# Attention's GpSimd queue: the low part of a head's weights made after the next head's first normalising instead of before it

## The chip, the cores and the metric

The kernel runs on one NeuronCore of a Trainium2 chip. The metric is the device time of one execution in microseconds (us). Engines are named as in the profile: PE is TensorE (PEld its weight loads), DVE is VectorE, ACT is ScalarE, POOL is GpSimd, SP is SyncE, which issues the DMAs used here.

## The reference, cut to what matters

One layer on a 4 x 256 x 256 input: a Mamba block with a residual and a LayerNorm, then an attention block and a mixture of experts, again with a LayerNorm. The change is in the attention, which is, for 16 heads of 128:

```python
q = einsum('bsh,dh->bsd', x, q_w).reshape(b, s, NH, QHD)[..., :NOPE]
scores = jnp.where(causal, einsum('bqnd,bknd->bnqk', q, k) * scale, -1000000000.0)
p = jax.nn.softmax(scores, axis=-1)
attn = einsum('bnqk,bknd->bqnd', p, v).reshape(b, s, NH * VD)
attn_out = einsum('bsd,hd->bsh', attn, o_w)
hid = hidden_states + attn_out
```

## The kernel before, in words

**Precision by parts.** A float32 operand is held as a high part, rounded by ACT, and a low part, the rest. A product is three matmuls (high by high, low by high, high by low: `three_passes`, L1032; `joined_passes`, L1041, puts two of them into one). So each weight slot needs its high part from ACT (`pack` in `scalar`, L1369) and its low part from POOL (`pack` in `gpsimd`, L1155).

**Stages.** The Mamba block takes about the first 270 us, attention lies between 270 and 547 us, the experts fill the rest. Attention works in four groups `g` of four heads `j`; a `step(g, j)` handles one head, and each head has four batch entries, `b` 0 to 3. An entry is counted by `n = 16 g + 4 j + b`. Groups 1 and 2 run in a hardware loop (`Fori`) on each engine, groups 0 and 3 are written out.

**One batch entry on its way.** PE makes the scores (`scores`, L1206); DVE takes the row maxima (`maxes`, L1475); ACT takes the exponentials and their sums (`exps`, L1380); DVE takes reciprocals of the sums (`one_over`, L1492, semaphore `rs_done`); POOL multiplies the rows by them in two instructions (`normalize`, L1160, semaphore `norm_done`); PE transposes three blocks (`turn`, L1218, which waits for `norm_done`); ACT and DVE take the high and low part of the transposed block (`high_p`, `low_p`), PE multiplies it by the values (`weigh`, L1230) and ACT and DVE split the result (`high_o`, `low_o`).

**The order is written by hand, in one list for each engine.** PE's list for one head `j` (L1296 to L1348) is, in short: `fill(0)`, scores of entry 2, **turn of entry 0**, `fill(1)`, scores of entry 3, **turn of entry 1**, weigh 0, `fill(2)`, weigh 1, `fill(3)`, **turn 2**, **turn 3**, `fill(4)`, weigh 2, scores of the next head's entry 0, weigh 3, scores of the next head's entry 1, `fill(5)`. A `fill` is a piece of the projections (queries, keys, values) for the next head. After the fourth head of groups 0, 1 and 2 PE runs `outputs(g)` (L1242): eight token tiles, each with three passes for four heads, 96 matmuls in all, which need the output weights of all four slots, in the columns 768 to 1024. In group 3 the last head has no fills, and the output projection is mixed into its step (`early_output`, L1255, and `last_pair`, L1262).

**POOL's list** for one head (`step` in `gpsimd`, L1166) is: normalise entries 1, 2 and 3 of this head, make the low part of weight slot `j`, normalise entry 0 of the next head. In a row it reads: entry 0, entry 1, entry 2, entry 3, pack, entry 0 of the next head, entry 1, and so on. A pack covers 128 x 1024 elements in groups 0 to 2 and 128 x 256 (`OUT_COLS`) in group 3. For the last head of all, only entry 1 is normalised on POOL and nothing follows the pack.

**Who waits for a pack.** Each pack raises `w_done`. On PE, `fill(0)` waits for the packs up to the next head's slot, made a group earlier; `fill(4)` of heads 2 and 3 for that of head 1 in this group; `outputs(g)` waits at its start for the pack of the group's last head; and `early_output(0)` for the pack of group 3's third head:

```python
        def outputs(g):
            pe.wait_ge(w_done, g * GH + 2 * GH)
```

On SP, the load of the next weights into the same raw slot waits for it (L1143, and L1152 for the first expert weights). A pack itself waits for ACT's high part (`wh_done`).

**The queues.** POOL executes its list strictly in the order written, and so do the others. DVE's list puts `one_over` of the next head's entries 0 and 1 at the end of a head's step (L1595, L1596); after a group's fourth head `fill(5)` stands in front of them, and `add_output` (L1517), which adds the output tiles to `hid`, behind them.

Of the kernel before, what the change touches and what calls it, by code (L numbers as in the profile page):

```python
# [30 lines left out]
GH = 4  # L31
# [1017 lines left out]
def attention_block(nc, ctx, d, keep, ps, space, rows):  # L1049
# [104 lines left out]
    def gpsimd(pool):  # L1154
        def pack(k, j, cols):  # L1155
            pool.wait_ge(wh_done, k + 1)
            nc.gpsimd.tensor_tensor(w[1][:, j, cols], raw[:, j, cols], w[0][:, j, cols].bitcast(F32),  # L1157
                                    ALU.subtract).then_inc(w_done, 1)

        def normalize(n, b):  # L1160
            pool.wait_ge(rs_done, n + 1)
            for t, cols, count in ((0, slice(0, P), P), (1, slice(P, 3 * P), 2 * P)):
                nc.gpsimd.tensor_tensor(p[:, b, cols], p[:, b, cols], rs[:, b, t:t + 1].to_broadcast([P, count]),  # L1163
                                        ALU.mult).then_inc(norm_done, 1)

        def step(g, j, cols):  # L1166
            n = g * (GH * BATCH) + j * BATCH
            last = isinstance(g, int) and g == LAST and j == GH - 1
            for b in range(1, 2 if last else BATCH):
                normalize(n + b, b)  # L1170
            pack(g * GH + (GH + j), j, cols)
            if not last:
                normalize(n + BATCH, 0)

        normalize(0, 0)
        for j in range(GH):
            step(0, j, slice(0, PACK))
        with pool.Fori(1, LAST) as g:
            for j in range(GH):
                step(g, j, slice(0, PACK))  # L1180
        for j in range(GH):
            step(LAST, j, OUT_COLS)
# [431 lines left out]
    def scores_over(engine):  # L1614
        engine.wait_ge(s_ready, NH * BATCH)

    return (sync, gpsimd, tensor, scalar, vector), (late_output, last_high, last_sum, summed, scores_over)


# [680 lines left out]
```

## Time and profile before

| What | Value |
|---|---|
| Median of 3 runs | 772.72 us |
| Lowest and highest run | 771.75 and 774.58 us |
| Span of the profiled execution, first to last instruction | 770.4 us |
| Mean granted clock of TensorE | 0.989 of full speed |
| PE busy | 733.2 us, 95% of the span |
| POOL busy | 343.4 us, 45% of the span |
| DVE and ACT busy | 568.5 us (74%) and 458.4 us (60%) |

The profiled execution's own time is given by its span; the median of the runs is 2.3 us above it, which is what lies before the first and after the last instruction and the scatter between executions. Times in the rows below are counted from the start of the span. In a timeline row the first number is the start and the second the duration, both in us; the brackets at the end give the idle time of that engine just before and the instruction that ended it. Rows with "x4" stand for instructions that follow one another without a gap: a POOL row of four L1163 instructions is the normalising of two batch entries.

### The profile page before, as it was taken

What the parts mean: (1) busy time and instruction counts of PE and PEld (TensorE: products, weight loads), DVE (VectorE), ACT (ScalarE), POOL (GpSimd) and SP (SyncE); (2) the same over time, 40 slices, a digit from 0 to 9 for tenths busy, and PEclk for the clock granted to TensorE, in tenths of its full rate; (3) what the DMA queues carried; (4) which work ended last, traced back from release to release, by engine and by line L of the source; (5) the groups of instructions that cost most, each with busy time, mean ns of one, the idle gap of its engine ahead of it and who ended that gap; (6) DMA issues with size and microseconds to landing.
All of it is one profiled execution on the core that took longest, in us unless ns stands there. A gap on an engine that the chain in (4) does not pass through costs nothing.

```text
span 770.4 us, 12306 instructions
## 1 busy us (share of the span) xinstructions
PE 733.2 (95%) x4036; PEld 572.4 (74%) x4036; DVE 568.5 (74%) x1222; ACT 458.4 (60%) x1022; POOL 343.4 (45%) x305
## 2 busy tenths in 40 slices
PE   7996899999989999999999999998999999999996
PEld 3443455455546888898889989987879888888986
DVE  3689999998899678847884876677665655647376
ACT  4699869777765467727763675475753433425153
POOL 1006989999779733513432443132334222313130
PEclk9998999999999999999999999999999999999999
DMA  8022433433221200000010110000318551515101
GB/s 326 17 76 80 111 111 96 127 102 108 68 88 57 81 29 29 29 28 29 29 56 0 45 37 28 22 22 27 117 32 226 143 159 48 162 50 169 48 0 55
DMA packets 25212, 59.02 MB, mean 77 GB/s; under 512 B 3616, under 2 KB 5152, under 8 KB 25040
## 3 DMA queue, kind: packets, MB, share of 16 engines
q1 hardware_dynamic: 25024, 58.21, 25.0%
q8 instruction: 23, 0.38, 0.2%
q10 hardware_dynamic: 144, 0.26, 0.1%
q14 instruction: 21, 0.17, 0.1%
HBM read 57.21 MB, written 1.25 MB: 76 GB/s over the span
## 4 chain that ended last, share of the span: by engine, by line
PE 52%; issue 18%; DVE 13%; POOL 11%; ACT 5%; DMA 0%; DVEq 0%; POOLq 0%; SPq 0%; ACTq 0%
PE ps L1036 11%; PE ps L1038 10%; PE ps L1037 10%; PE ps L551 8%; POOL a_p L1163 4%; POOL m_ring L408 3%; PE ps L500 3%; DVE m_ring L905 3%; POOL a_wl L1157 3%; PE ps L456 2%; PE ps L509 2%; PE ps L1226 2%; PE ps L555 2%; DVE e_aw L2080 1%; DVE e_sg L2072 1%
## 5 line engine op out<-in xcount | busy, mean ns | idle before, releaser
L1163 POOL TENSOR_TENSOR a_p<-a_p,a_rs 128x128 f32<-128x128 f32 x124 | 58.9, 507 | 166.4 <-DVE a_rs L1494 166.4
L551 PE MATMUL ps<-m_ring,ident 128*128 128x512 f32 x256 | 120.5, 598 | 5.5 <-POOL m_ring L408 5.4
L1733 POOL TENSOR_TENSOR e_wl<-raw,e_wh 128x512 fp32r<-128x512 f32 (+1 forms) x55 | 57.4, 1053 | 150.8 <-ACT e_wh L1873 78.2
L408 POOL TENSOR_TENSOR m_ring<-m_ring,m_c_sb 128x1024 f32<-128x1024 f32 x40 | 94.3, 2365 | 15.2 <-DVE m_ring L905 13.8
L400 POOL TENSOR_TENSOR m_ring<-m_du,m_b_sb 128x1024 f32<-128x1024 f32 x31 | 73.4, 2366 | 59.9 <-DVE m_ring L892 59.9
L551 PEld LDWEIGHTS ps<-m_ring,ident 128*128 128x128 f32 x256 | 46.8, 190 | 49.7 <-issue 37.0
L1383 ACT ACTIVATE a_p<-a_p,a_nmax 128x128 f32<-128x128 f32 (+1 forms) x128 | 57.0, 447 | 37.4 <-DVE a_nmax L1487 37.1
L1036 PE MATMUL ps<-a_rowsh,e_wh 128*128 128x512 f32 x200 | 78.2, 391 | 0.0
L1037 PE MATMUL ps<-a_rowsl,e_wh 128*128 128x512 f32 x200 | 77.9, 389 | 0.0
L1038 PE MATMUL ps<-a_rowsh,e_wl 128*128 128x512 f32 x200 | 77.9, 389 | 0.0
L905 DVE TENSOR_TENSOR_SCAN m_ring<-m_first,ps 128x1024 f32<-128x1024 f32 x32 | 72.8, 2276 | 6.6 <-ACT ps L754 4.4
L905 DVE TENSOR_TENSOR_SCAN m_ring<-ps,m_ring 128x1024 f32<-128x1024 f32 x32 | 72.7, 2273 | 0.1
L1918 ACT ACTIVATE e_sg<-ps 128x512 f32<-128x512 f32 x50 | 29.2, 588 | 67.5 <-PE ps L1038 67.5
L754 ACT ACTIVATE ps<-m_delta,m_negA 128x510 f32<-128x510 f32 x64 | 41.5, 680 | 35.4 <-DVE m_ring L905 35.4
L1922 ACT ACTIVATE e_ah<-e_aw 128x512 fp32r<-128x512 f32 x50 | 31.5, 630 | 46.0 <-DVE e_aw L2080 40.4
L1036 PE MATMUL ps<-e_wh,e_ah 128*128 128x256 f32 x200 | 56.0, 280 | 1.7 <-DVE hid L2091 1.7
L1037 PE MATMUL ps<-e_wl,e_ah 128*128 128x256 f32 x200 | 55.5, 277 | 0.0
L1038 PE MATMUL ps<-e_wh,e_al 128*128 128x256 f32 x200 | 55.5, 277 | 0.0
L2072 DVE TENSOR_TENSOR e_sg<-e_sg,ps 128x512 f32<-128x512 f32 x44 | 30.2, 687 | 31.1 <-PE ps L1038 23.6
L1036 PE MATMUL ps<-a_rowsh,a_wh 128*128 128x512 f32 x128 | 52.2, 407 | 0.0
L1038 PE MATMUL ps<-a_rowsh,a_wl 128*128 128x512 f32 x128 | 50.6, 396 | 0.0
L1037 PE MATMUL ps<-a_rowsl,a_wh 128*128 128x512 f32 x128 | 50.5, 394 | 0.0
(233 smaller groups left out, 2118.1 us busy)
## 6 DMA issues: line engine op xcount, KB each, us to landing
raw<-in_expert_w SPq DMA_DIRECT2D x30, 384.0 KB, 3.4
raw<-in_attn_w SPq DMA_DIRECT2D x20, 512.0 KB, 3.3
m_c_sb<-bc SPq DMA_DIRECT2D x40, 256.0 KB, 3.5
m_b_sb<-bc SPq DMA_DIRECT2D x32, 256.0 KB, 4.1
e_wb<-wt SPq DMA_DIRECT2D x18, 256.0 KB, 4.6
e_wb<-wt SPq DMA_DIRECT2D x4, 448.0 KB, 5.7
e_wb<-wt SPq DMA_DIRECT2D x4, 384.0 KB, 4.3
x<-in_x_tok SPq DMA_DIRECT2D x1, 1024.0 KB, 9.5
```

The source lines that it names most:

```text
L400: nc.gpsimd.tensor_tensor(split(slot(n)), du[:, pair_of(ph):pair_of(ph) + 2, halves(ph)], b_sb[:, k % B_BUFS:k % B_BUFS + 1, :].to_broadca ...
L408: nc.gpsimd.tensor_tensor(split(slot(n)), split(slot(n)), c_sb[:, k % C_BUFS:k % C_BUFS + 1, :].to_broadcast([P, 2, HALF]), ALU.mult).then ...
L551: nc.tensor.matmul(ps[:, Y_BANK + c, :], ident[:, :], slot(n)[:, c * HALF:(c + 1) * HALF], start=False, stop=False, skip_group_check=True) ...
L754: e = nc.scalar.activation(decay_of(n)[:, c * HALF:(c + 1) * HALF].rearrange("p (b t) -> p b t", b=2)[:, :, 1:], delta[:, pair_of(ph) + c, ...
L905: nc.vector.tensor_tensor_scan(slot(n), decay_of(n), unit_in, 0.0, ALU.mult, ALU.add).then_inc(scan_done, 1)
L1036: nc.tensor.matmul(out, lh, rh, start=start, stop=False, skip_group_check=True)
L1037: nc.tensor.matmul(out, lh, rl, start=False, stop=False, skip_group_check=True)
L1038: return nc.tensor.matmul(out, ll, rh, start=False, stop=stop, skip_group_check=True)
L1163: nc.gpsimd.tensor_tensor(p[:, b, cols], p[:, b, cols], rs[:, b, t:t + 1].to_broadcast([P, count]), ALU.mult).then_inc(norm_done, 1)
L1383: e = nc.scalar.activation(p[:, b, cols], p[:, b, cols], ACT.Exp, scale=-1.0, bias=nmax[:, b, t:t + 1], accum_out=sums[:, b, t:t + 1])
L1733: nc.gpsimd.tensor_tensor(w[1][:, k, cols], raw[:, k, cols], w[0][:, k, cols].bitcast(F32), ALU.subtract).then_inc(low, 1)
L2072: nc.vector.tensor_tensor(sg[:, slot, :], sg[:, slot, :], ps[:, 2 + slot, :], ALU.mult).then_inc(up_done, 1)
```

## The change

In POOL's list the pack of a head changes places with the normalising of the next head's entry 0. Nothing is added and nothing is left out, and no other engine's list changes. The row of work becomes: entry 2, entry 3, entry 0 of the next head, pack, entry 1 of the next head. For the very last head nothing follows the pack and the order stays.

```diff
@@ -1168,9 +1168,9 @@
             last = isinstance(g, int) and g == LAST and j == GH - 1
             for b in range(1, 2 if last else BATCH):
                 normalize(n + b, b)
-            pack(g * GH + (GH + j), j, cols)
             if not last:
                 normalize(n + BATCH, 0)
+            pack(g * GH + (GH + j), j, cols)
```

## Rows read from the trace of the kernel before

**Rows 1.** The page: busy time of PE, and the whole chain that ended last.
```profile
PE 733.2 (95%) x4036; PEld 572.4 (74%) x4036; DVE 568.5 (74%) x1222; ACT 458.4 (60%) x1022; POOL 343.4 (45%) x305
PE 52%; issue 18%; DVE 13%; POOL 11%; ACT 5%; DMA 0%; DVEq 0%; POOLq 0%; SPq 0%; ACTq 0%
```

**Rows 2.** The chain of waits, 330 to 560 us: start, us, what (three pieces).
```profile
352.05 2.43 POOL a_wl L1157
354.48 4.31 issue
359.19 1.54 POOL a_p L1163 x3
```

**Rows 3.** The timeline of POOL, 352 to 377 us: a pack and normalisings, two heads.
```profile
352.05 2.43 POOL L1157 TENSOR_TENSOR a_wl<-raw,a_wh 128x1024 fp32r<-128x1024 f32 x1 [0.55 <-ACT a_wh L1371]
358.83 1.90 POOL L1163 TENSOR_TENSOR a_p<-a_p,a_rs 128x128 f32<-128x128 f32 x4 [4.35 <-DVE a_rs L1494]
364.54 1.90 POOL L1163 TENSOR_TENSOR a_p<-a_p,a_rs 128x128 f32<-128x128 f32 x4 [3.82 <-DVE a_rs L1494]
```

**Rows 4.** Groups of POOL's instructions by line and shape, attention's pack and normalising.
```profile
L1163 POOL TENSOR_TENSOR a_p<-a_p,a_rs 128x256 f32<-128x256 f32 x62 | 38.1, 614 | 0.0
L1157 POOL TENSOR_TENSOR a_wl<-raw,a_wh 128x1024 fp32r<-128x1024 f32 x12 | 29.1, 2426 | 6.6 <-ACT a_wh L1371 6.6
L1163 POOL TENSOR_TENSOR a_p<-a_p,a_rs 128x128 f32<-128x128 f32 x62 | 24.8, 400 | 166.4 <-DVE a_rs L1494 166.4
L1157 POOL TENSOR_TENSOR a_wl<-raw,a_wh 128x256 fp32r<-128x256 f32 x4 | 3.0, 744 | 4.9 <-ACT a_wh L1371 4.9
```

**Rows 5.** The timeline of PE, 359 to 363 us: turns of entries 0 and 1.
```profile
359.85 0.55 PE L1226 MATMUL ps<-ident,a_p 128*128 128x128 f32 x3 [0.19 <-POOL a_p L1163]
360.15 0.48 PE L1036 MATMUL ps<-a_rowsh,a_wh 128*128 128x512 f32 x1
...
362.11 0.28 PE L1038 MATMUL ps<-a_k,a_ql 128*128 128x256 f32 x1
362.23 0.49 PE L1226 MATMUL ps<-ident,a_p 128*128 128x128 f32 x3
362.47 0.36 PE L1036 MATMUL ps<-a_pT,a_vh 128*128 128x256 f32 x1
```

**Rows 6.** The timeline of POOL at the ends of groups 0, 1 and 2.
```profile
332.94 1.90 POOL L1163 TENSOR_TENSOR a_p<-a_p,a_rs 128x128 f32<-128x128 f32 x4 [4.93 <-DVE a_rs L1494]
...
396.87 2.43 POOL L1157 TENSOR_TENSOR a_wl<-raw,a_wh 128x1024 fp32r<-128x1024 f32 x1 [0.56 <-ACT a_wh L1371]
404.24 1.90 POOL L1163 TENSOR_TENSOR a_p<-a_p,a_rs 128x128 f32<-128x128 f32 x4 [4.94 <-DVE a_rs L1494]
...
475.54 1.91 POOL L1163 TENSOR_TENSOR a_p<-a_p,a_rs 128x128 f32<-128x128 f32 x4 [4.96 <-DVE a_rs L1494]
```

**Rows 7.** The timeline of PE there: first output matmuls, and group 1's inner wait.
```profile
331.08 0.28 PE L1036 MATMUL ps<-a_wh,a_oh 128*128 128x256 f32 x1
...
402.34 0.28 PE L1036 MATMUL ps<-a_wh,a_oh 128*128 128x256 f32 x1
...
403.64 0.28 PE L1038 MATMUL ps<-a_wh,a_ol 128*128 128x256 f32 x1
404.14 0.39 PE L1036 MATMUL ps<-a_wh,a_oh 128*128 128x256 f32 x1 [0.23 <-DVE a_vl L1472]
...
473.61 0.28 PE L1036 MATMUL ps<-a_wh,a_oh 128*128 128x256 f32 x1
```

**Rows 8.** Windows; columns: window, length, PE, PEld, DVE, ACT, POOL, granted clock, DMA, GB/s.
```profile
59.70:64.00 4.30, 0.00 (x0) 0.00 (x1) 4.16 (x7) 4.29 (x10) 0.17 (x1) 0.66 0.01 2
61.06:67.89 6.83, 3.89 (x11) 2.77 (x12) 6.66 (x5) 6.83 (x15) 4.06 (x2) 0.50 0.26 97
...
189.00:193.00 4.00, 2.85 (x16) 1.94 (x15) 4.00 (x2) 4.00 (x8) 4.00 (x2) 1.00 0.46 146
...
226.00:233.00 7.00, 4.85 (x19) 2.56 (x18) 7.00 (x4) 4.96 (x10) 4.85 (x3) 1.00 0.16 35
529.08:531.42 2.34, 0.00 (x1) 0.00 (x1) 1.90 (x12) 1.26 (x7) 1.02 (x3) 1.00 0.00 0
532.10:535.51 3.41, 3.41 (x18) 3.41 (x18) 1.32 (x7) 1.36 (x6) 0.19 (x1) 0.50 0.00 0
```

**Rows 9.** The timeline of POOL, PE and ACT in group 3's last step.
```profile
530.40 1.90 POOL L1163 TENSOR_TENSOR a_p<-a_p,a_rs 128x128 f32<-128x128 f32 x4 [5.83 <-DVE a_rs L1494]
...
532.62 0.41 PE L1036 MATMUL ps<-a_wh,a_oh 128*128 128x256 f32 x1
...
534.54 0.84 PE L1226 MATMUL ps<-ident,a_p 128*128 128x128 f32 x3
...
540.29 1.66 ACT L1866 ACTIVATE e_wh<-raw 128x512 fp32r<-128x512 f32 x3
```

**Rows 10.** DMA issues: what, KB each, us to landing.
```profile
raw<-in_expert_w SPq DMA_DIRECT2D x30, 384.0 KB, 3.4
raw<-in_attn_w SPq DMA_DIRECT2D x20, 512.0 KB, 3.3
```

## The prediction

> **What bounds the kernel now.** I read the page first, then the chain of waits through attention, then the timelines of POOL and PE side by side. PE is busy for 95% of the span, so the question for any move on POOL is whether PE comes to wait for it [rows 1]. The chain of waits seems to say that the pack matters: it runs through a pack of 2.43 us, 4.31 us of "issue", and then the normalising [rows 2]. The reader should look twice here. "Issue" is time for which the view names no cause, and the timeline of POOL names it: after the pack POOL sits idle for 4.35 us until DVE's reciprocals `rs` arrive [rows 3]. The pack is in front of the next head's entry 0 in the list, but entry 0 is not late because of it. Over the whole run, the 62 first instructions of a normalising waited 166.4 us for those reciprocals, and the 62 second ones waited for nothing [rows 4]. So the pack today fills a hole on POOL, and what POOL does at the start of a step is set by DVE.
>
> **What moves.** Fifteen of the sixteen packs move behind the next head's entry 0: twelve of 128x1024 at 2.426 us in groups 0 to 2, three of 128x256 at 0.744 us in group 3 [rows 4]. Entry 0 starts when its `rs` is there, as before, so it gains nothing. Call that start T. Two things get later: entry 1, which had followed entry 0 without a gap, and the pack itself.
>
> **Entry 1, inside a group.** The row at 358.83 is the normalising of entries 0 and 1, 1.90 us in all, ending at 360.73 [rows 3]. With 2.43 us of pack between them, entry 1 ends at 363.16; 0.05 us for the semaphore puts PE's transposes at 363.2. (Entry 0 costs 0.40 + 0.61 us, less a little overlap, and PE's turn of entry 0 starts at 359.85, within 0.05 us of that [rows 4, 5].) PE reaches the turn of entry 1 at 362.23, without a wait [rows 5]. It had 1.5 us to spare, covered by `fill(1)` and scores; 2.43 us is more. The new wait is 0.95 us, and a turn that had to wait is followed by its next matmul 0.30 us later (359.85 to 360.15) instead of 0.24 us (362.23 to 362.47) [rows 5]: about 1.0 us. Behind the waiting turn on PE stand weigh 0, `fill(2)` and everything that follows, up to the scores of the next head, from which the next T comes. So the whole loop shifts and nothing gives the time back: turns 2 and 3 need normalisings that hang on ACT and DVE work behind the turn of entry 1, so these slip by no more than PE does. There are three such heads in each of groups 0, 1 and 2: 9 x 1.0 = **9.0 us**. The bounds are 0.9 and 1.1 us each from the same rows; if that slack on ACT and DVE hid half of it, 0.5. In group 3 the pack is 0.744 us, half of the 1.5 us to spare: nothing. In its last step entry 1 would be ready at 530.40 + 1.90 + 0.75 = 533.05, and PE turns it at 534.54 [rows 9].
>
> **The pack itself, at the end of a group.** `outputs(g)` starts with a wait for the pack of the group's fourth head. Now that pack ends at 399.3, and PE begins the outputs at 402.34 with no wait [rows 6, 7]. Entry 0 of the next group starts only at T = 404.24 [rows 6], because DVE takes its reciprocals behind the low part of `fill(5)`. So the moved pack runs from T + 0.95 to T + 3.37, and PE starts at T + 3.41 = 407.65 instead of 402.34: 5.31 us. The other two group ends give 332.94 + 3.41 - 331.08 = 5.27 and 475.54 + 3.41 - 473.61 = 5.34 us [rows 6, 7]. The wait within the outputs, 403.64 to 404.14 where 0.12 us is the usual step, goes away beneath it and returns 0.4 us [rows 7]. Net 4.9 us, three times: **14.7 us**. T itself doesn't move: scores, `fill(5)`, DVE and ACT work up to it all lie ahead of the outputs. Behind PE's wait stand only the outputs and the next group; nobody else can go on for long, since the next head's turns come after the outputs.
>
> **The clock after such a wait.** A PE that idles for 5.3 us may lose its full clock. After the 4.30 us gap that ended at 64.00 the granted clock was 0.50, or 1.2 instead of 2.4 GHz, from 61.06 to 67.89, that is for 3.89 us of work; after the 2.34 us gap that ended at 531.42 it was 0.50 from 532.10 to 535.51 [rows 8]. Half speed over 3.4 to 3.9 us loses 1.7 to 1.95 us, and the outputs are dense PE work, so all of it counts. I take 1.8 us, nearest to the row of the longest gap with most of its low clock after the gap: 3 x 1.8 = **5.4 us**. The bounds are none, and twice the row of 3.41 us, a loss of 3.4 us each. The Trainium skill, "TensorE: Matmul & The Clock Gate", in its part on the clock gate, says that the low rate is the default state and that only sustained activity lifts it, and under "HAM oscillation" that a kernel which lets PE idle between bursts pays the cold start at each burst. Taken for all twelve new waits, that rule would give 12 dips, which is the second rival below; taken for none, the sum is the first rival. The trace stands between: around a gap of 1.16 us the clock stayed at 1.00 (189 to 193 us), and even around one of 2.08 us (226 to 233 us) [rows 8]. So I count the three long waits and not the nine of 1.0 us.
>
> **Costed at nothing.** `early_output(0)` needs the third pack of group 3: 530.40 + 0.95 + 0.75 = 532.1, and PE gets there at 532.62 [rows 9]. `fill(4)` needs packs that still end before the turn of entry 1. On SP, the loads that wait for a moved pack go out about 8 us later (behind a pack that ends at 362.2 instead of 354.5) [rows 3]; they land 3.3 us after issue [rows 10] and are used a group later, some 70 us. Of the expert loads, the third goes out near 532.1, lands 3.4 us later at 535.5, and ACT wants it at 540.29 [rows 9, 10]: 4.8 us of cover. If that cover went, ACT's weight split would slip by what is missing. ACT's high part is long there when a moved pack starts, so the 0.55 us wait in front of the packs goes, worth nothing since POOL idles after it.
>
> **Sum.** 9.0 + 14.7 + 5.4 = 29.1 us on a profiled span of 770.4 us gives 799.5; with the 2.3 us by which the median of 772.7 lies above that span, 801.8 us. That is 3.8% slower; from no change about 0.5% (3.9 us) can be told.
>
> **The rivals.**
> - *The clock holds through the three long waits.* For it: the 2.08 us gap without a drop. Against it: 5.3 us is longer than every gap on record, and the 4.30 us one did drop. 772.7 + 9.0 + 14.7 = 796.4 us. Chance 0.12.
> - *The clock drops after all twelve waits.* Nine more times 1.8 us: 801.8 + 16.2 = 818 us. For it: the dip after only 2.34 us. Against it: the full clock around 1.16 us [rows 8]. This is where the clock-gate rule of the Trainium skill's page "TensorE: Matmul & The Clock Gate" would lead if every gap counted. Chance 0.04.
> - *Not slower: the pack really holds up entry 0.* This is the chain of waits taken at its word [rows 2]. It decides if `rs` is there before the pack's place in the list is over; then entry 0 starts 2.43 us earlier, entry 1 where it was, and the pack ends only 0.95 us later, well before PE's outputs. PE would gain its wait at the turn of entry 0, 0.35 us between the end of the scores and 359.85 [rows 5], some twelve times: 772.7 - 4.2 = 768.5 us. Against it: POOL idles 4.35 to 4.96 us between pack and entry 0, for `rs` [rows 3, 6]. Chance 0.01.
> - *No change:* PE makes up the delay in waits further on, because another engine sets the pace. Against it: PE's only wait for POOL within a step is those 0.19 us, and it shifts with T. 772.7 us. Chance 0.02.
>
> **How the numbers follow.** The forecast has 0.81. Its own range runs from in-group waits of 0.9 us with 1.0 us of clock loss (772.7 + 8.1 + 14.7 + 3.0 = 798.5) to 1.1 us with the full 3.4 us (772.7 + 9.9 + 15.3 + 10.2 = 808.1). To hold 8 in 10 it is drawn down over the rival with a steady clock and in-group waits a little below 1.0, less 1 us of scatter: 794 to 808 us. Faster 0.01, same 0.02, slower 0.97.
>
> **What would show it.** In the changed profile: POOL's order entry 0, pack, entry 1 with no idle between; PE's turn of entry 1 waiting about 0.95 us for L1163, nine times; the first output matmul waiting about 5.3 us for L1157, three times, with a granted clock of 0.50 behind it; T's idle on POOL unchanged in cause (`rs`) and longer, about 7 us, as no pack fills it. The prediction is wrong if PE's waits for L1157 are missing, if the in-group waits exceed 1.5 us, or if the clock falls inside the groups.

## The result and the profile after

The changed kernel takes 803.75 us (803.2 to 805.23), the kernel before 772.67 us beside it: the ratio is 1.0396, with a 95% interval of 1.0372 to 1.042. It is slower by 31.1 us. The forecast was 801.8 us, within 794 to 808.

The profiled execution has a span of 803.1 us against 770.4. The stage that holds the change carries nearly all of it. Here are windows of both kernels from the first turn of attention to the first turn of its last head (columns as in Rows 8), first before:

```profile
273.59:531.42 257.83, 252.05 (x1758) 229.09 (x1759) 189.04 (x717) 158.42 (x462) 88.25 (x136) 1.00 0.09 30
```

and after, with the three stretches of low clock inside it:

```profile
274.62:563.32 288.70, 261.04 (x1759) 237.62 (x1759) 190.91 (x717) 160.28 (x462) 86.66 (x135) 0.96 0.08 25
338.58:345.40 6.82, 5.22 (x24) 5.22 (x25) 0.42 (x1) 0.00 (x0) 2.48 (x3) 0.50 0.22 79
420.50:427.32 6.82, 5.69 (x26) 5.69 (x27) 0.59 (x2) 0.00 (x0) 1.93 (x3) 0.50 0.21 79
502.42:509.25 6.83, 5.99 (x28) 6.00 (x29) 0.84 (x2) 0.00 (x0) 1.64 (x3) 0.50 0.25 79
```

Attention grew from 257.83 to 288.70 us, by 30.87. The instruction counts are the same to within one, and DVE, ACT and POOL have the same work in both to within 2 us. What grew is idle time on PE (from 5.8 to 27.7 us) and time at half clock (PE's busy time went from 252.05 to 261.04 us). The other 1.8 us of the spans lie 1.0 us ahead of attention, where the program is the same, and 0.8 us behind the last head's first turn, where of the change only one small pack falls.

The timeline of POOL after, for a head inside group 1 and for the end of that group, answers to [rows 3, 6]:

```profile
385.81 0.97 POOL L1163 TENSOR_TENSOR a_p<-a_p,a_rs 128x128 f32<-128x128 f32 x2 [7.88 <-DVE a_rs L1494]
386.74 2.42 POOL L1157 TENSOR_TENSOR a_wl<-raw,a_wh 128x1024 fp32r<-128x1024 f32 x1
389.13 0.97 POOL L1163 TENSOR_TENSOR a_p<-a_p,a_rs 128x128 f32<-128x128 f32 x2
...
418.24 0.97 POOL L1163 TENSOR_TENSOR a_p<-a_p,a_rs 128x128 f32<-128x128 f32 x2 [8.46 <-DVE a_rs L1494]
419.16 2.34 POOL L1157 TENSOR_TENSOR a_wl<-raw,a_wh 128x1024 fp32r<-128x1024 f32 x1
421.46 0.97 POOL L1163 TENSOR_TENSOR a_p<-a_p,a_rs 128x128 f32<-128x128 f32 x2
...
451.52 0.97 POOL L1163 TENSOR_TENSOR a_p<-a_p,a_rs 128x128 f32<-128x128 f32 x2 [7.31 <-DVE a_rs L1494]
```

The row of four normalising instructions is split by the pack. Entry 0 still begins when the reciprocals come, and POOL idles for 7.3 to 8.5 us ahead of it where it idled 4.35 to 4.96 us with a pack of 2.43 us in front: the hole is the same, only empty. PE at the same places, the turn of entry 1 and the first output matmul, answers to [rows 5, 7]:

```profile
389.09 0.28 PE L1038 MATMUL ps<-a_k,a_ql 128*128 128x256 f32 x1
390.15 0.44 PE L1226 MATMUL ps<-ident,a_p 128*128 128x128 f32 x2 [0.78 <-POOL a_p L1163]
...
416.14 0.28 PE L1038 MATMUL ps<-a_wh,a_rowsl 128*128 128x256 f32 x1
421.63 0.58 PE L1036 MATMUL ps<-a_wh,a_oh 128*128 128x256 f32 x1 [5.21 <-POOL a_wl L1157]
422.01 0.41 PE L1037 MATMUL ps<-a_wl,a_oh 128*128 128x256 f32 x1
422.22 0.41 PE L1038 MATMUL ps<-a_wh,a_ol 128*128 128x256 f32 x1
...
427.46 0.28 PE L1036 MATMUL ps<-a_wh,a_oh 128*128 128x256 f32 x1
427.58 0.28 PE L1037 MATMUL ps<-a_wl,a_oh 128*128 128x256 f32 x1
```

The turn of entry 1 follows the scores by 1.06 us where it followed by 0.12, and the outputs follow `fill(5)` by 5.49 us where they followed by 0.11. The last four lines give the price of the low clock: at 0.50 an output matmul starts 0.21 us after the one ahead of it, at 1.00 it starts 0.12 us after it, so each costs 0.09 us more. The waits of PE over the whole run (waiting engine and line, releaser, us in total, times, longest) add the two up:

```profile
PE ps L1036 <- POOL a_wl L1157: 15.5, 3, 5.2
PE ps L1226 <- POOL a_p L1163: 12.3, 23, 2.3
```

The first line did not exist before. The second stood at 5.2 us, 13 times: ten waits more, of which nine, of 0.77 or 0.78 us each, are the predicted ones; the tenth is a wait for an entry 0, as there were before.

### The profile page after: what moved, and what is told of

It reads as the page before. It is cut to its first block, busy times and chain, and to the rows that moved or that the text cites. A ratio compares the mean times of both kernels' runs of the same rounds, so it can differ in the third digit from the quotient of the medians.

```text
span 803.1 us, 12306 instructions
## 1 busy us (share of the span) xinstructions
PE 743.6 (93%) x4036; PEld 581.9 (72%) x4036; DVE 572.0 (71%) x1222; ACT 460.3 (57%) x1022; POOL 342.5 (43%) x305
## 4 chain that ended last, share of the span: by engine, by line
PE 36%; issue 18%; POOL 8%; DVE 7%; ACT 3%; POOLq 0%; DVEq 0%; ACTq 0%
PE ps L1036 10%; PE ps L1038 10%; PE ps L1037 10%; POOL a_p L1163 5%; POOL a_wl L1157 4%; PE ps L551 2%; PE ps L1226 1%; DVE e_aw L2080 1%; DVE e_sg L2072 1%; PE ps L555 1%; ACT a_p L1383 1%; DVE a_ol L1511 1%; DVE a_vl L1472 1%; PE ps L500 1%; ACT e_sg L1918 0%
## 5 line engine op out<-in xcount | busy, mean ns | idle before, releaser
L1036 PE MATMUL ps<-a_wh,a_oh 128*128 128x256 f32 x128 | 40.8, 319 | 15.7 <-POOL a_wl L1157 15.5
L1375 ACT ACTIVATE a_qh<-ps 128x512 fp32r<-128x512 f32 x32 | 18.9, 590 | 58.7 <-PE ps L1038 58.1
```

The costliest lines, as they stand in the source:

```text
L1036: nc.tensor.matmul(out, lh, rh, start=start, stop=False, skip_group_check=True)
```

## The experiments

All times stand beside runs of the kernel before on the same chip, 772.5 us. For each run the window from attention's first turn to the first turn of its last head is given too, since that is where the program differs; before it is 257.83 us, with the changed order 288.70.

**1. Only inside the groups.** The pack goes behind entry 0 for `j < GH - 1` and stays in front at a group's end.

```diff
-            pack(g * GH + (GH + j), j, cols)
+            late = j < GH - 1
+            if not late:
+                pack(g * GH + (GH + j), j, cols)
             if not last:
                 normalize(n + BATCH, 0)
+            if late:
+                pack(g * GH + (GH + j), j, cols)
```

> The pack moves behind the next head's entry 0 only for the first three heads of each group; at a group's end it stays in front, as before. Theory (nine waits of entry 1's turn, 0.97 us each, full clock): 772.7 + 8.8 = 781.5 us, granted clock 1.00 inside the groups, PE's waits for L1163 about 0.77 us at the turn of entry 1. Rival (the clock falls after these waits too): 781.5 + 9 x 1.8 = 797.7 us. Rival (the group ends alone explain the loss): 772.7 us.

Measured: 782.0 us, ratio 1.0124 (1.0107 to 1.0141). The window:

```profile
273.60:540.28 266.68, 253.27 (x1759) 229.84 (x1759) 190.72 (x717) 160.31 (x462) 87.29 (x135) 1.00 0.09 28
```

It is 8.85 us longer than before, 0.98 us for each of the nine heads of groups 0 to 2, and the granted clock is 1.00. (The edit moves the small packs of group 3 too; no turn of an entry 1 waits there.) Both rivals fall: nine waits of 1 us cost what they last, and no clock.

**2. Only at the group ends.** The same edit with `late = j == GH - 1 and not last`.

> The pack moves behind the next head's entry 0 only at the ends of groups 0, 1 and 2. Theory (three waits of the outputs for the pack with a low clock after each, 7.4 us each by the changed kernel's own heads): 772.7 + 22.1 = 794.8 us, granted clock 0.50 for 5 to 6 us of output matmuls, three times. Rival (in-group waits cost nothing by themselves, everything comes from the group ends): 803.7 us.

Measured: 794.94 us, ratio 1.0303 (1.0284 to 1.0321). The window, and the low clock from the first output matmul on, three times:

```profile
272.90:551.24 278.34, 257.87 (x1758) 235.02 (x1759) 189.32 (x717) 158.39 (x462) 87.98 (x136) 0.96 0.08 28
335.59:339.46 3.87, 3.87 (x18) 3.87 (x19) 0.42 (x1) 0.00 (x0) 0.87 (x2) 0.50 0.36 135
413.55:417.96 4.41, 4.41 (x20) 4.41 (x21) 0.42 (x1) 0.00 (x0) 0.80 (x2) 0.50 0.34 123
491.72:496.47 4.75, 4.75 (x22) 4.75 (x23) 0.42 (x1) 0.00 (x0) 0.81 (x2) 0.50 0.36 114
```

That is 20.51 us over before. Here 3.9 to 4.75 us of outputs ran at half clock; with the full change it was 5.2 to 6.0 us. So the two halves, 8.85 + 20.51 = 29.36 us, fall 1.5 us short of the whole, 30.87. The full change runs six output matmuls more at half clock in each of the three places (24, 26 and 28 against 18, 20 and 22); 18 of them at 0.09 us are 1.6 us, so the shortfall lies there.

**3. The group ends, with PE kept busy.** Added to the second run, ahead of the outputs' wait; the extra matmuls write a part of PSUM that nobody reads.

```diff
+            for _ in range(44):
+                nc.tensor.matmul(ps[:, 4, 0:256], xn[0][:, 0, 0:P], xn[0][:, 0, 0:256], start=True, stop=True,
+                                 skip_group_check=True)
             pe.wait_ge(w_done, g * GH + 2 * GH)
```

> As the run that moves the pack only at the group ends, but PE runs 44 matmuls of 256 columns on data at hand, into an unused part of PSUM that nobody reads, ahead of its wait for the pack: extra work, about 5 us, that fills the wait. Theory (the loss is a wait plus a low clock): outputs begin at the same moment after T, clock stays 1.00, 794.8 - 3 x 2.6 = 787.0 us. Rival (the low clock costs nothing, the wait is all): 794.8 us. Rival (the extra matmuls only push the outputs back): above 794.8 us.

Measured: 789.33 us, ratio 1.0214 (1.018 to 1.0248). The window, then PE's timeline at the end of group 1 and POOL's:

```profile
273.79:546.51 272.72, 267.71 (x1891) 245.01 (x1891) 189.31 (x717) 158.37 (x462) 88.08 (x136) 1.00 0.09 28
```

```profile
407.49 5.44 PE L1249 MATMUL ps<-a_rowsh 128*128 128x256 f32 x44
412.86 0.38 PE L1036 MATMUL ps<-a_wh,a_oh 128*128 128x256 f32 x1
```

```profile
409.38 0.97 POOL L1163 TENSOR_TENSOR a_p<-a_p,a_rs 128x128 f32<-128x128 f32 x2 [7.92 <-DVE a_rs L1501]
410.31 2.42 POOL L1157 TENSOR_TENSOR a_wl<-raw,a_wh 128x1024 fp32r<-128x1024 f32 x1
```

The outputs begin 3.48 us after entry 0, against 3.40 us in the second run (410.15 to 413.55) and 3.39 us in the changed kernel: the wait is all there, and the filler itself adds 0.08 us. But the clock stays at 1.00, and 5.6 us come back (278.34 to 272.72), 1.9 us for each group end. A kernel gets faster by doing 132 matmuls more. The 60 matmuls that ran at half clock in the second run, at 0.09 us, are 5.4 us: the same by another way. What is left, 272.72 - 257.83 = 14.89 us, is the wait, 4.96 us each. The gain was smaller than expected (2.6 us each), because the expectation took the low clock of the full change, and the second run has less of it.

**4. Behind both entries.** Inside groups 0 to 2 the pack goes behind entries 0 and 1 of the next head; group ends and group 3 stay as before. Cut to its core:

```diff
+            if not early and j < GH - 1:
+                for b in range(2):
+                    normalize(n + (BATCH + b), b)
+                pack(g * GH + (GH + j), j, cols)
+                return
```

> For the first three heads of groups 0 to 2 the pack goes one place further still, behind the next head's entries 0 and 1; group ends and group 3 as before. Theory (a late pack costs nothing by itself, only entry 1 behind it does): PE has no new wait, 772.7 us, same within 0.5%. Rival (the later w_done itself costs, by weight loads or fill(4)): between 775 and 782 us. Rival (entry 2 then waits for the pack): 0.5 us or more per head, 777 us or more.

Measured: 774.41 us, ratio 1.0026 (1.0012 to 1.0041). This is more than nothing by its interval, so it was run a second time:

> The run with the pack behind entries 0 and 1 once more, for a second profile. Theory (its 1.9 us lie in the stage ahead of attention, where the program is unchanged and its duration differs between executions): the span from the first to the last head's entry 0 again 257.7 to 257.9 us, the time 772 to 775 us. Rival (the late pack costs something outside attention): again 1.5 us or more above before, with the stage ahead of attention again longer by 3 us.

Measured: 772.63 us, ratio 0.9996 (0.998 to 1.0011). The window and POOL's timeline of this second run:

```profile
272.77:530.48 257.71, 252.31 (x1759) 229.31 (x1759) 189.07 (x717) 158.33 (x462) 87.81 (x136) 1.00 0.09 30
```

```profile
357.98 1.90 POOL L1163 TENSOR_TENSOR a_p<-a_p,a_rs 128x128 f32<-128x128 f32 x4 [7.31 <-DVE a_rs L1500]
359.84 2.42 POOL L1157 TENSOR_TENSOR a_wl<-raw,a_wh 128x1024 fp32r<-128x1024 f32 x1
363.69 1.90 POOL L1163 TENSOR_TENSOR a_p<-a_p,a_rs 128x128 f32<-128x128 f32 x4 [1.43 <-DVE a_rs L1500]
```

The window is 257.71 us here and 257.70 in the first run, the same as before. In the first run's profile it was the stage ahead of attention, which the edit doesn't touch, that was longer by 3.4 us; why that stage differs between executions was not tried. A pack that ends later still than in the change costs nothing when no entry that PE is about to need stands behind it, and POOL still has 1.43 us of idle before entry 2. So the loss inside the groups is entry 1's, not the pack's.

**5. Twice in front.** The order of before, but every pack of 128x1024 is done twice over, with the same values. Cut to its core, the instruction that is added:

```diff
+            if again is not None:
+                nc.gpsimd.tensor_tensor(w[1][:, j, cols], raw[:, j, cols], w[0][:, j, cols].bitcast(F32),
+                                        ALU.subtract).then_inc(packed, 1)
+                pool.wait_ge(packed, again)
```

> The order of before, in front of entry 0, but every pack of 128x1024 is done twice (12 more of 2.43 us on POOL). Theory (in front, the pack lies in a hole of 4.35 us and holds up nobody; at a group's end it would end at about 401.7 where PE comes at 402.3): 772.5 us, same within 0.5%. Rival (the pack in front does hold up entry 0, as the chain of waits draws it): 12 x 2.43 us more, 801.7 us.

Measured: 772.62 us, ratio 0.9999 (0.9986 to 1.0012). POOL's timeline:

```profile
352.50 2.43 POOL L1159 TENSOR_TENSOR a_wl<-raw,a_wh 128x1024 fp32r<-128x1024 f32 x1 [0.55 <-ACT a_wh L1376]
355.01 2.44 POOL L1162 TENSOR_TENSOR a_wl<-raw,a_wh 128x1024 fp32r<-128x1024 f32 x1
359.27 1.90 POOL L1168 TENSOR_TENSOR a_p<-a_p,a_rs 128x128 f32<-128x128 f32 x4 [1.82 <-DVE a_rs L1499]
```

Twelve more packs, 29 us of work on POOL, cost nothing: even the second ends 1.82 us before the reciprocals come. In front of entry 0 the pack held up nobody, although the chain of waits before ran through it.

**6. Inside the groups, twice.** The first run with the pack done twice in its late place.

> As the run that moves the pack only inside the groups, but there the pack is done twice, so entry 1 comes another 2.43 us later, nine times (group ends: one pack, in front). Theory (entry 1's lateness goes straight to PE): 782.0 + 9 x 2.4 = 803.6 us with the clock at 1.00; if gaps of about 3.2 us in the matmuls also lower the clock, up to 9 x 1.8 more, 820 us. Rival (PE makes up part of it in later waits): below 800 us.

Measured: 815.32 us, ratio 1.0538 (1.0512 to 1.0565). The window, then three of the nine heads with a gap of 3.2 us on PE:

```profile
273.86:575.09 301.23, 266.51 (x1759) 240.97 (x1759) 190.99 (x717) 160.31 (x462) 108.23 (x144) 0.95 0.08 24
290.00:298.00 8.00, 4.79 (x22) 4.12 (x21) 3.69 (x14) 2.97 (x11) 5.70 (x8) 0.79 0.18 66
...
396.00:406.00 10.00, 6.79 (x40) 5.73 (x41) 5.93 (x24) 5.40 (x15) 7.38 (x8) 1.00 0.16 52
...
462.00:472.00 10.00, 6.79 (x28) 5.88 (x27) 3.97 (x15) 3.40 (x12) 6.09 (x8) 0.66 0.15 52
```

Two heads kept the full clock (that at 396 us is one). POOL's timeline gives that head's length, from its entry 0 to the next head's:

```profile
394.86 0.97 POOL L1168 TENSOR_TENSOR a_p<-a_p,a_rs 128x128 f32<-128x128 f32 x2 [10.18 <-DVE a_rs L1503]
...
413.20 0.97 POOL L1168 TENSOR_TENSOR a_p<-a_p,a_rs 128x128 f32<-128x128 f32 x2 [7.86 <-DVE a_rs L1503]
```

and before, where entry 0 heads a row of four instructions and the pack lies in the hole ahead of it:

```profile
373.77 1.90 POOL L1163 TENSOR_TENSOR a_p<-a_p,a_rs 128x128 f32<-128x128 f32 x4 [4.34 <-DVE a_rs L1494]
...
388.70 1.90 POOL L1163 TENSOR_TENSOR a_p<-a_p,a_rs 128x128 f32<-128x128 f32 x4 [4.34 <-DVE a_rs L1494]
```

That is 18.34 us against 14.93: 3.41 us, which is the single pack's 0.98 plus one more pack of 2.43. Entry 1's lateness goes to PE one for one. Nine times 3.41 are 30.7 of the 43.4 us by which the window grew; the other 12.7 us lie in the seven heads in which the clock fell, 1.8 us each on average.

**7. An attempt to beat both.** DVE normalises entry 0 itself, behind its reciprocals, and POOL does entries 1 to 3. Cut to its core (the turns then wait for the right semaphore):

```diff
             one_over(n + (BATCH + 1), 1)
+            normalize(n + BATCH, 0, norm_first)
```

> An attempt to beat both: VectorE itself normalises entry 0 of each head, right behind the reciprocals, and GpSimd only entries 1 to 3, with the pack behind them. Theory (PE waits 0.2 to 0.35 us for entry 0 in each head today; VectorE's two instructions took 0.55 us together against 0.98 on GpSimd and need no other engine's semaphore): up to 13 x 0.3 us less, 768.6 to 772.5 us. Rival (0.5 us more on VectorE in each head delays its low parts, which PE then waits for): up to 16 x 0.5 us more, 780 us.

Measured: 773.08 us, ratio 0.9996 (0.9983 to 1.0009): no difference. Its window:

```profile
275.15:534.05 258.90, 254.90 (x1758) 229.67 (x1758) 196.97 (x743) 159.35 (x462) 74.99 (x106) 1.00 0.09 30
```

DVE carries 7.9 us more (189.04 to 196.97), and the window is 1.1 us longer, not shorter. PE's timeline at the turn of entry 0 shows where the gain goes, here and then before (there the turn is at 359.85, [rows 5]):

```profile
361.35 0.28 PE L1038 MATMUL ps<-a_k,a_ql 128*128 128x256 f32 x1
361.56 0.55 PE L1226 MATMUL ps<-ident,a_p 128*128 128x128 f32 x3
362.16 0.50 PE L1036 MATMUL ps<-a_rowsh,a_wh 128*128 128x512 f32 x1
```

```profile
359.38 0.28 PE L1038 MATMUL ps<-a_k,a_ql 128*128 128x256 f32 x1
```

The turn comes 0.21 us after the scores instead of 0.47, but the first matmul behind it comes 0.60 us after the turn instead of 0.30, so PE gets past it no sooner (0.81 us against 0.77). What that matmul waits for is not shown. No version here beats the kernel before.

## Why the prediction was right, and which term was off

- **What bounds the stage.** That "issue" in the chain hides the wait for `rs`, and that the pack lay in a hole, held: the fifth run doubles it at no cost, and the rival "the pack holds up entry 0" falls with it. "No change" falls by the result.
- **Entry 1 inside a group.** Predicted nine times 1.0 us, 9.0 in all; run 1 measures 8.85 us. That it goes to PE without being made up is shown by run 6, with 3.41 us for a pack more; that it is entry 1 and not the late pack, by run 4.
- **The pack at a group's end.** Predicted a later start of 5.3 us less the 0.4 us wait within the outputs, 14.7 us for three; run 3, where the clock stays full, measures 14.89, of which some 0.2 is the filler's.
- **The clock.** This is the term that was mis-sized: 1.8 us each, 5.4 in all. In the changed kernel it is what is left of 30.87 us after the other two, 30.87 - 8.85 - 14.89 = 7.1 us, or 2.4 us each; the 78 output matmuls at half clock, at 0.09 us more each, give 7.0. The step that missed was to take the work at low clock from the gaps of 2.34 and 4.30 us, 3.4 to 3.9 us. The low stretches after were 6.8 us long, as in rows 8 behind the gap of 4.30 us; but there 2.9 us of the stretch fell into the gap, and here 0.8 to 1.6 us, so that 5.2 to 6.0 us of work were left in it. Nor does the gap alone fix the price: waits of 5.1 to 5.2 us cost 1.9 us each in run 2, near the 1.8, so part of how close the term came is luck. The true size lay within the stated bounds, and the miss of 1.7 us is the distance between the 29.1 us of the sum and the 30.87 us of the window. (The profiled execution is the longest of its four runs; its span lies 3.6 us above the 799.5 that the sum gives, half of it outside the window.)
- **The rivals on the clock.** It fell after all three long waits, so the first rival is out; it didn't fall after the nine short ones (run 1, 1.00), so the second is out. The Trainium skill, "TensorE: Matmul & The Clock Gate", under "HAM oscillation", has a kernel in which each wait between bursts is long enough for the clock to be throttled again, so that every burst starts cold. The trace agrees for the three gaps of 5.1 to 5.2 us; the nine of 0.8 us, which the prediction's second rival counted under the same rule, were not such waits.
- **Costed at nothing.** Later loads and later weights for `fill(4)` in groups 0 to 2 cost nothing that can be seen: run 4 makes the pack later still and keeps 257.7 us. In group 3, which run 4 leaves as it was, no turn of an entry 1 waits after the change.

## What to carry to other kernels

An item in an in-order list costs what it delays behind it, not what it lasts: before moving one, find the idle time it sits in, and see who waits for the thing that will now stand behind it. A piece of the chain of waits followed by unexplained time is no evidence of a cost; the idle time of that engine in its own timeline, and its releaser, decide. And an item for which the matmul engine waits late should be priced twice, once for the wait and once for the clock after it: here the waits of 5.1 to 5.2 us cost both, the waits of 0.8 us only the first.

## What the runs showed of the hardware that was not expected

Whether the clock fell could not be told from the length of the gap alone: gaps of 3.2 us on PE were followed by a granted clock of 0.50 in seven heads of nine in run 6, and two kept 1.00. The kernel before shows the same. Around its gap of 2.08 us the clock stayed at 1.00 [rows 8], but 1.1 us after the end of a gap of 1.9 us it fell, a row that the prediction did not weigh and that speaks for its second rival:

```profile
95.20:98.60 3.40, 3.40 (x12) 2.27 (x11) 1.66 (x1) 2.06 (x4) 3.40 (x2) 0.50 0.42 148
```

Nor did the length of the gap tell how long the low clock lasted. It was 6.8 us after each gap of 5.1 to 5.2 us, but after the gap of 2.34 us ahead of the last head it was 3.4 us before [rows 8] and 6.8 us in run 1:

```profile
539.61:546.44 6.83, 6.16 (x29) 6.17 (x30) 2.98 (x16) 2.96 (x11) 2.23 (x5) 0.50 0.22 58
```

After the gaps of 3.2 us in run 6 it was 3.4 us five times and 6.8 us twice. Only the part of the stretch in which PE has work costs time (3.9 to 4.75 us of work in run 2, 5.2 to 6.0 us after the full change). Filling the gap with 44 matmuls that nobody needs gave back 1.9 us each time.
